# Second convolution's bias: VectorE's maximum and GpSimd's sum in place of a product of ones on TensorE

## The edit

The product of ones is removed. GpSimd adds half the bias to X in a new stage `add_bias`, after the gather of the same turn. VectorE takes the maximum of PSUM with the negative of half the bias into a staging tile in SBUF, and then adds that tile to X. The tables for the three bf16 parts give way to two scalings.

```diff
-LATE_POOL = ((3, "add_half"), (0, "gather"), (4, "l3_params"), (1, "l2_params"))
+LATE_POOL = ((3, "add_half"), (0, "gather"), (3, "add_bias"), (4, "l3_params"), (1, "l2_params"))
...
+            def add_bias(g, par):
+                if g == 0:
+                    pool.wait_ge(s("c2_tables"), 2)
+                pool.wait_ge(s("l2_half"), g + 1)
+                nc.gpsimd.tensor_tensor(tiles(group(X, g)), tiles(group(X, g)), repeated(c2_half[:], GT),
+                                        ALU.add).then_inc(s("l2_bias"), 1)
...
-            nc.vector.memset(ones_bf[:], 1.0)
-            nc.vector.memset(c2_rows[:], 0.0).then_inc(s("c2_zeroed"), 1)
...
-            nc.vector.tensor_scalar(rest[0][:], rows[:, R_C2, :], 0.5, None, ALU.mult).then_inc(s("c2_chain"), 1)
-            for k in range(3):
...
+            nc.vector.tensor_scalar(c2_half[:], rows[:, R_C2, :], 0.5, None, ALU.mult).then_inc(s("c2_tables"), 1)
+            nc.vector.tensor_scalar(c2_neg[:], rows[:, R_C2, :], -0.5, None, ALU.mult).then_inc(s("c2_tables"), 1)
...
             def conv2_out(g, par):
 
                 dve.wait_ge(s("l2_c2"), g + 1)
-                dve.wait_ge(s("l2_half"), g + 1)
-                nc.vector.scalar_tensor_tensor(group(X, g), PS[:, BANK["conv2"], :], 0.0, group(X, g), ALU.max,
-                                               ALU.add).then_inc(s("l2_x"), 1)
+                past(dve, s("l3_t"), g - 1)
+                nc.vector.tensor_tensor(tiles(late[:, L3_H, par, :]), tiles(PS[:, BANK["conv2"], :]),
+                                        repeated(c2_neg[:], GT), ALU.max).then_inc(s("l2_m"), 1)
+                dve.wait_ge(s("l2_bias"), g + 1)
+                dve.wait_ge(s("l2_m"), g + 1)
+                nc.vector.tensor_tensor(group(X, g), late[:, L3_H, par, :], group(X, g), ALU.add).then_inc(s("l2_x"), 1)
...
             def l2_c2(g, par):
                 pe.wait_ge(s("l2_n2e"), g + 1)
-                past(pe, s("l2_x"), g)
+                past(pe, s("l2_m"), g)
                 per_token_tile(BANK["conv2"], early[:, L2_R, par, :], mats[:, M_L2, :])
-                mm(tiles(PS[:, BANK["conv2"], :]), ones_bf[:], repeated(c2_rows[:], GT), start=False, stop=False,
-                   skip_group_check=True)
                 mm(PS[:, BANK["conv2"], :], AT[:], early[:, L2_N2, par, :], start=False, stop=True,
                    skip_group_check=True).then_inc(s("l2_c2"), 1)
```

More of the change, by code:

```diff
@@ L177, in build @@
         bg0_agg = sb("bg0_agg", [P, P])
-        c2_part = sb("c2_part", [P, P], BF16)
-        c2_rows = sb("c2_rows", [P, P], BF16)
-        ones_bf = sb("ones_bf", [P, P], BF16)
+        c2_half = sb("c2_half", [P, P])
+        c2_neg = sb("c2_neg", [P, P])
         mask = sb("mask", [P, P])
@@ L427, in add_half_input @@
                                         ALU.add).then_inc(s("l2_half"), 1)
-            stages = {"gather": gather, "l2_params": norm_params("l2"), "add_half": add_half_input,
+            def add_bias(g, par):
[4 more added lines that the diff above has]
+                                        ALU.add).then_inc(s("l2_bias"), 1)
+            stages = {"gather": gather, "l2_params": norm_params("l2"), "add_half": add_half_input, "add_bias": add_bias,
                       "l3_params": norm_params("l3")}
@@ L648, in _ @@
             nc.vector.tensor_scalar(mask[:], A[:], 0.0, MASKED, ALU.is_equal, ALU.mult)
-            nc.vector.memset(ones_bf[:], 1.0)
-            nc.vector.memset(c2_rows[:], 0.0).then_inc(s("c2_zeroed"), 1)
-            dve.wait_ge(s("c2_zeroed"), 1)
-            dve.wait_ge(s("ahat_ready"), 1)
-            rest = (An, Dinv, An)
-            nc.vector.tensor_scalar(rest[0][:], rows[:, R_C2, :], 0.5, None, ALU.mult).then_inc(s("c2_chain"), 1)
-            for k in range(3):
[L657 to L663, removed]
+            nc.vector.tensor_scalar(c2_half[:], rows[:, R_C2, :], 0.5, None, ALU.mult).then_inc(s("c2_tables"), 1)
+            nc.vector.tensor_scalar(c2_neg[:], rows[:, R_C2, :], -0.5, None, ALU.mult).then_inc(s("c2_tables"), 1)
             dve.wait_ge(mats_in, 16)
```

## The computation

```python
def _graph_conv(x, adj, w_loop, w_neigh, b):
    loop = jnp.einsum('bnd,dh->bnh', x, w_loop)
    neigh = jnp.einsum('nm,bmh->bnh', adj, jnp.einsum('bnd,dh->bnh', x, w_neigh))
    return loop + neigh + b
...
h = jax.nn.relu(_graph_conv(x, adj, w1_loop, w1_neigh, b1))
h = jax.nn.relu(_graph_conv(h, adj, w2_loop, w2_neigh, b2))
return (x + h) * 0.5
...
h = jnp.maximum(_layernorm(x, axis=-1), 0.0)
x = x + _L2_gnn_ref(h, adj, L2_gnn_w1_loop, L2_gnn_w1_neigh, L2_gnn_b1, L2_gnn_w2_loop, L2_gnn_w2_neigh, L2_gnn_b2)
h = jnp.maximum(_layernorm(x, axis=-1), 0.0)
x = x + _L3_gnn_ref(h, adj, L3_gnn_W, L3_gnn_a)
```

## Baseline

| what | value |
|---|---|
| time, median of 3 runs (lowest to highest) | 587.11 us (585.95 to 587.28) |
| the profiled execution: its own time, its span | 586.22 us, 584.1 us |
| granted TensorE clock, mean | 0.993 |
| busy over the span: TensorE, VectorE, ScalarE, GpSimd | 95%, 82%, 75%, 26% |
| busy from 500 to 520 us: TensorE, VectorE, ScalarE, GpSimd | 19.98, 17.81, 16.17, 12.07 us |
| from one turn's second convolution to the next, 454.20 to 541.38 us | 9.69 us (9 turns) |
| product of ones (521.63) to the start of the matmul after it (521.85) | 0.22 us |
| GpSimd's sum of half the input at 410.85, on either side of which VectorE's L825 and L803 run | 1.51 us (others 1.27 us) |

### Its profile

The page is one execution under the profiler, slowest core; times in us unless marked ns, Lnnn a source line. Parts: engine busy times, 40 slices in busy tenths (PEclk is TensorE's granted clock), DMA queues, the critical chain, the costliest instruction groups (busy, mean ns, idle before and its releaser), DMA issues.

```text
span 584.1 us, 9601 instructions
## 1 busy us (share of the span) xinstructions
PE 555.1 (95%) x2924; PEld 431.7 (74%) x2924; DVE 476.4 (82%) x1341; ACT 438.7 (75%) x906; POOL 152.8 (26%) x242
## 2 busy tenths in 40 slices
PE   6999999999989999999999999999989999999974
PEld 3554444788877888888888889777668787878753
DVE  6998787899758999988878778887578989898773
ACT  3998783999868798879676675665568878787762
POOL 3441002323640000000000002321275656564310
PEclk9999999999999999999999999999999999999997
DMA  8300000030000000000000000000000010101001
GB/s 254 112 2 1 0 1 1 2 145 1 2 0 1 1 0 2 0 1 1 2 0 1 1 1 0 1 2 1 1 0 20 20 37 20 37 19 38 20 37 54
DMA packets 5841, 12.22 MB, mean 21 GB/s; under 512 B 1056, under 2 KB 1440, under 8 KB 5664
## 3 DMA queue, kind: packets, MB, share of 16 engines
q1 hardware_dynamic: 4752, 10.49, 5.0%
q10 hardware_dynamic: 1040, 1.14, 0.8%
HBM read 7.43 MB, written 4.19 MB: 20 GB/s over the span
## 4 chain that ended last, share of the span: by engine, by line
PE 54%; DVE 6%; ACT 4%; issue 2%; POOL 1%; DVEq 0%; ACTq 0%
PE PS L1045 19%; PE PS L1054 11%; PE PS L842 7%; PE PS L849 4%; PE PS L996 3%; PE PS L1020 2%; PE PS L979 2%; PE PS L962 2%; PE PS L964 2%; PE PS L1006 1%; ACT gates L555 1%; ACT early L323 1%; DVE cell L805 1%; DVE ig L803 1%; DVE gates L821 1%
## 5 line engine op out<-in xcount | busy, mean ns | idle before, releaser
L555 ACT ACTIVATE gates<-PS,gate_bias 128x512 f32<-128x512 f32 (+1 forms) x230 | 145.0, 672 | 32.0 <-PE PS L1054 22.5
L1045 PE MATMUL PS<-h_hi,w 128*128 128x512 f32 (+1 forms) x460 | 145.7, 385 | 3.4 <-DVE h_lo L724 1.4
L1045 PEld LDWEIGHTS PS<-h_hi,w 128*128 128x128 f32 x460 | 86.4, 188 | 21.2 <-issue 3.1
L1045 PE MATMUL PS<-h_lo,w 128*128 128x512 f32 (+1 forms) x230 | 88.1, 383 | 0.0
L1054 PE MATMUL PS<-s_hi,w 128*128 128x512 f32 (+1 forms) x256 | 82.1, 381 | 1.1 <-DVE s_lo L825 1.0
L421 POOL TENSOR_TENSOR early<-h_hi,h_lo 128x512 f32<-128x512 f32 x16 | 21.3, 1339 | 193.6 <-DVE h_lo L825 193.6
L340 DVE BATCH_NORM_STATS2 tstats<-X 128x6 f32<-128x128 f32 x256 | 55.7, 280 | 5.1 <-DMA X<-in_x 3.8
L821 DVE TENSOR_TENSOR gates<-gates 128x512 f32<-128x512 f32 (+1 forms) x66 | 44.3, 671 | 16.0 <-ACT gates L569 15.6
L1054 PEld LDWEIGHTS PS<-s_hi,w 128*128 128x128 f32 x256 | 48.1, 188 | 9.6 <-DVE s_lo L825 2.0
L569 ACT ACTIVATE gates<-cell 128x512 f32<-128x512 f32 (+1 forms) x50 | 30.6, 611 | 31.8 <-DVE cell L808 31.6
L323 ACT ACTIVATE st<-X,norm 128x128 f32<-128x128 f32 x112 | 47.3, 508 | 6.8 <-POOL norm L383 6.8
(11 more groups left out here) (133 smaller groups left out, 1176.7 us busy)
## 6 DMA issues: line engine op xcount, KB each, us to landing
X<-in_x SPq DMA_DIRECT2D x16, 256.0 KB, 3.8
out<-X SPq DMA_DIRECT2D x16, 256.0 KB, 2.0
raw_w<-in_lstm SPq DMA_DIRECT2D x1, 2048.0 KB, 8.2
mats<-in_mats ACTq DMA_DIRECT2D x1, 640.0 KB, 8.0
rows<-in_rows ACTq DMA_DIRECT2D x1, 192.0 KB, 6.7
mats<-in_mats ACTq DMA_DIRECT2D x1, 128.0 KB, 4.2
mats<-in_mats ACTq DMA_DIRECT2D x1, 64.0 KB, 3.2
A<-in_adj ACTq DMA_DIRECT2D x2, 16.0 KB, 3.6
```

The costliest lines, as they stand in the source:

```text
L555: nc.scalar.activation(gates[:, n % 2, gate, 0:width(p)], bank(gate, n, p), func, bias=gate_bias[:, col:col + 1]).then_inc(s(name + "_done ...
L1045: last = mm(bank(gate, n, p), wt[:, p - 1, gate, :], windows((h_hi, h_lo)[part], p, j, half, u), start=k == 0, stop=k == 2 and j == 0)
```

## Measured

The edit cost 1.1% of the run time.

| | before | after |
|---|---|---|
| time, median (lowest to highest), 12 runs each | 586.91 us (584.88 to 589.19) | 593.23 us (589.82 to 596.38) |
| the profiled execution: its own time, its span | 586.22, 584.1 us | 593.29, 591.5 us |
| granted TensorE clock, mean over the span | 0.993 | 0.978 |
| busy from 455 to 535 us: TensorE, VectorE | 79.92, 71.21 us | 78.70, 78.03 us |

The ratio is 1.0106, 95% interval 1.0082 to 1.0130: 6.3 us slower.

The account below looks back on a forecast made before the run. TensorE was taken to set the last phase's 9.69 us turn, with VectorE taking over at 9.96 us after the change. Terms of +3.0 (11 steady turns), +0.5 (entry) and about +0.6 (end) led to a stated 590.8 us, range 585.2 to 594.5.

Parts of the forecast that it names:

- The sum waits for GpSimd's gather: Last phase, every turn: VectorE's new sum of two SBUF tiles waits for the end of GpSimd's gather, some 0.5 us.
- The size per turn: Steady turns of the last phase: VectorE's turn becomes 9.96 us against 9.69, +0.27 in each of 11, +3.0 us.
- TensorE sets the pace, so its relief counts in full: Last phase: TensorE has no gap in its 9.69 us turn; removing 0.22 us alone would give 9.47.
- The counter-case: Last phase: sum misses the gather, TensorE keeps pace at 9.47 us, total 585.3 us; chance of over 0.3% faster 0.14.
- The entry and the end: Last phase: first group's result on the chain, +0.5 us; in the last turn VectorE reaches the values' copy about 0.6 late.
- The setup removed early: Setup ahead of the last phase: its removal is hidden, so no time was counted for it.

## Afterwards

### Why the prediction had the direction and half the size

The change took a product of ones off TensorE and split VectorE's last instruction of the second convolution into a maximum out of PSUM and a sum of two SBUF tiles, with a bias sum on GpSimd. The forecast was 590.8 us, 3.7 us over the 587.11 known then; it became 593.23, from 586.91 (ratio 1.0106, 1.0082 to 1.0130). The main cause of the 6.3 us is VectorE's longer work at that place, in two forms. About half, some 3 us, is one late copy in the tail (the last two groups' attention), where TensorE also stands idle sooner and its clock falls early. The other half is the sum held back by GpSimd in the turns (2.0 us) and the extra instruction at both ends.

- **The sum waits for GpSimd's gather.** Right. It took 1.06 us in the steady turns where it takes 0.69 alone, and ended 0.54 us after the gather. With the gather, and in the last turns the bias sum, started only after it, it took 0.69 us, and a kernel whose tail was filled with matmuls that nobody uses fell from 589.21 to 587.20 us. The Trainium skill, "SBUF — State Buffer", section "Who interferes with whom", says that VectorE and GpSimd share a pair of ports under an exclusive lock, that a VectorE instruction with two SBUF inputs contends with a GpSimd one that reads SBUF, and that issue order decides who blocks. This case's trace agrees in both directions: GpSimd's bias sum, issued under VectorE's, took 1.72 us instead of 1.26.
- **The size per turn.** The forecast held the sum back by 0.5 us and came to a turn of 9.96 us, +0.27 over eleven turns, 3.0 us. The sum lost 0.37 us, although it was issued 0.52 us before the gather's end; the turn became 9.80 us, +0.11. The thirteen steps between the copies of the values grew by 1.41 us in all. The term was mis-sized by a factor of two. The rows of the kernel before had the same shortfall: the product of two SBUF tiles at 412.02 was issued 0.34 us before the end of GpSimd's sum (410.85 and 1.51 us) and lost 0.21.
- **TensorE sets the pace, so its relief counts in full.** The counter-case let the turn fall to 9.47 us, the whole 0.22 us of the product, and the time to 585.3, if the sum was not held back. That step failed. With the product taken out of the kernel before and nothing put in its place, the turn was 9.65 us and the time 585.12 against 586.43 (ratio 0.9987, 0.9971 to 1.0002); with the sum no longer held back in the changed kernel it was 9.65 too. In the kernel before, the weights of the values' matmuls already waited 0.52 us in every steady turn for ScalarE's copy; without the product they waited 0.74, so the 0.22 us became waiting. From the transposed probabilities to these weights it takes 5.30 us with the product and 5.31 without. That ScalarE's unbroken row of five stages sets this time is read from the trace; no run shortened it.
- **The entry and the end.** Forecast +0.5 and +0.6, measured +0.58 and +0.65 us. Right. The setup removed early is hidden, as forecast: from the first to the last aggregation of the batch statistics around it the traces show 34.24 us before and 34.23 after.
- **The clock in the tail.** Left out of the sum, and the largest miss. The 0.65 us by which VectorE's last second-convolution result delays a copy of the values, together with the 0.22 us by which TensorE gets there sooner, turned TensorE's gap before the scores' transposes from 0.79 into 1.65 us. The granted clock went from 1.00 (2.4 GHz) to 0.50 at about 568.7 us and stayed there, where before it fell at about 576.5. With the last group alone done the old way the gap was 0.79 us again, the clock held to about 579 us, and the kernel took 588.53 us instead of 593.23. With unused matmuls in the tail the changed kernel took 589.21 us and the one of before 585.55: 4.0 us back against 0.9, so 3.1 us of the loss (2.7 when the kernel before beside each is allowed for, 3.15 by the profiles' last phases). At the entry the gap grew from 1.41 to 2.42 us for the same two reasons, and in two of the four profiles with that gap the clock fell there as well, which cost 0.9 and 1.1 us. The Trainium skill, "TensorE: Matmul & The Clock Gate", section "Part 1: The HAM clock gate (the "warmup" mystery)", says that the gate follows how busy the array has been recently; the traces agree, as filling the gaps kept the clock at 1.00.
- **The sum.** The terms, 3.0, 0.5 and 0.6, added to 587.11 give 591.2 us, not 590.8; where the 0.4 went the prediction does not say. That the total came so near is in part luck: 1.6 us too much for the turns stands against some 3 us that the clock took and no term held.

So the loss splits into 3.1 us for the clock in the tail, 2.0 for the held-up sum (589.21 to 587.20; 1.9 in the steps of the profiles), and 1.65 for both ends and the entry's clock, less what TensorE's relief gave: 6.8 us over the 586.43 that the kernel before took beside these runs, 6.3 over the 586.91 beside the changed kernel. The 0.5 us between the two lies in the first term, which alone compares times of both sets. The counter-case's condition, a sum that misses GpSimd's operations, brought no gain over the kernel before even when it was made true: 587.20 against 586.47 us (ratio 1.0008, 0.9997 to 1.0020), although that kernel's tail was filled as well.

### What to carry to other kernels

Where an instruction of VectorE gets a second SBUF input, look at what GpSimd does in the same stretch of the trace; the one who comes second pays for the overlap, here 0.37 us a turn. Before counting an engine's saved time in full, look how long its inputs are ready, on TensorE those of its weight loads too: matmuls without a gap hid a weight load that waited 0.52 us for ScalarE in every turn, and of 0.22 us removed only 0.04 came back. And a small delay in a thinly filled tail is priced with what it does to TensorE's clock: here a copy 0.65 us late, with TensorE 0.22 us sooner, cost some 3 us more.

### What was not expected of the hardware

- One gap moved the fall of the clock in the tail: with 0.79 us ahead of the transposes it holds another 11 to 12 us in the kernel before and in the one whose last group was done the old way; with 1.65 us, in the changed kernel, it is at half from inside the gap to the end, some 23 us. The same gap does not always do that: in the changed kernel with the gather held behind the sum, 1.66 us were followed by transposes at full clock, half clock from about 571.5 to 575 us and full clock again to about 581.7. The entry's gap of 2.42 us brought the clock down in two profiles of four. The changed kernel's twelve runs lie between 589.82 us at a mean granted clock of 0.992 and 596.38 at 0.973.
- The hold-up of a VectorE operation on two SBUF tiles is shorter than the overlap by about 0.14 us. Issued 0.34, 0.52, 0.63 and 1.00 us before the end of the GpSimd operation, it lost 0.21, 0.37, 0.49 and 0.87 us, and each time it ended 0.54 to 0.56 us after that end. No run shows why.
- The part ahead of the last phase, the same work in every kernel here but for some setup, ended between 416.2 and 418.3 us in eight profiles: 416.2 to 416.8 in the four where TensorE's clock held between 10 and 20 us, 417.5 to 418.3 in the four where it did not. A difference of 2 us between two single spans says nothing in this case; the last phase had to be cut out of them.
